# Two transformer blocks on one core: new bank use, a tail in halves and a new order of stages in the end of the kernel

## What was changed

In the final stretch alone, stage `b` of pairs 1 and 3 writes its scores to the `turn_ps` banks, and stage `s` of pairs 5 and 7 to the `score_ps` banks; the waits for free banks are written for any user of either pair. At the end, the reciprocal and the product behind the last `y` run in two halves of the tokens; the second half of `op1` waits for its own half and writes to a `turn_ps` bank, the sum is taken for each half, and each half is stored by a DMA of its own. The orders of the last pass and of the final stretch are new on TensorE, ScalarE, VectorE and GpSimd. (SyncE follows TensorE's order.) The texts of the first and the steady pass are wrapped differently, with the same words. The new orders of the last pass on ScalarE and GpSimd are left out here.

```diff
@@ -85,113 +85,119 @@
...
     "tensor": {
...
         "last": """
-            ln1b ln1a rt1 score:2 gate score rt2 tr1 norm norm:2 norm:1 up gate:1 score:3 turn q1 k1 score:1 norm:3
-            score:4 down score:5 norm:4 turn:2 turn:1 up:1 score:6 turn:3 gate:2 score:7 v1 w1 w1:1 w1:2 norm:5 w1:3
-            up:2 l1 norm:6 turn:4 h1 score:8 value down:1 turn:5 norm:7 gate:3 norm:8 turn:6 score:9 norm:9 score:10
-            turn:7 down:2 score:11 turn:8 norm:10 value:1 score:12 norm:11 turn:9 h1:1 h1:2 score:13 norm:12 gate:4
-            b turn:10 up:3 turn:11 score:14 turn:12 score:15 norm:13 value:2 norm:14 b:1 norm:15 turn:13 up:4 b:2
-            turn:14 gate:5 h1:3 turn:15 b:3 mp down:3 value:3 b:4 up:5 m down:4 gate:6 b:5 up:6 gate:7 up:7 s b:6
-            down:5 op0 s:1 mp:1 b:7 down:6 down:7 s:2 +ln1a y s:3 +ln1b m:1 w2 +tr1 s:4 y:1 s:6 +q1 +k1 +l1 s:5 y:2
-            s:7 +w1 y:3 +w1:3 +w1:2 +w1:1 op1
+            ln1a norm:4 gate ln1b rt1 score:2 norm score score:3 tr1 score:4 l1 norm:1 up turn gate:1 q1 rt2
+            k1 score:8 h1 norm:2 turn:2 score:5 up:1 down norm:11 h1:2 score:1 norm:3 turn:3 gate:2 score:6
+            v1 turn:1 w1 w1:2 w1:1 turn:4 score:7 w1:3 turn:7 score:10 up:2 score:11 norm:13 norm:7 norm:8
+            value h1:3 h1:1 down:1 gate:3 score:13 turn:6 down:2 turn:5 score:12 gate:4 norm:10 turn:8
+            turn:10 norm:12 b norm:9 value:1 turn:9 up:3 score:15 score:9 norm:15 turn:14 turn:11 mp value:2
+            b:1 turn:12 mp:1 up:4 norm:5 b:2 turn:13 gate:5 b:3 down:3 turn:15 norm:6 up:5 b:4 value:3
+            gate:7 m norm:14 down:4 s score:14 b:5 gate:6 up:7 up:6 b:6 down:5 s:1 b:7 down:6 op0 s:2 down:7
+            y s:3 m:1 w2 +tr1 s:4 y:1 s:6 +ln1b +q1 +k1 s:7 y:2 +w1:3 +l1 +w1:1 s:5 y:3 +w1 +ln1a +w1:2 op1
         """,
         "final": """
-            h1:2 h1:3 v1 fetch h1 mp b b:1 w2 quant:5 b:2 b:4 ymx mp:1 h1:1 qmax b:5 m quant b:3 b:7 s fetch:1 b:6
-            s:3 s:2 s:1 quant:3 m:1 y s:4 y:1 quant:1 s:5 s:7 y:2 quant:2 s:6 quant:6 quant:7 y:3 op1 quant:4
+            b:3 v1 b b:4 h1:3 b:2 mp b:1 w2 m s:3 b:5 fetch:1 fetch h1:1 quant b:6 s:1 qmax b:7 s:2 h1 y
+            quant:3 quant:5 s ymx m:1 s:7 h1:2 y:1 s:6 s:5 s:4 y:2 quant:1 y:3 quant:6 quant:4 quant:7
+            quant:2 op1 mp:1
         """,
     },
     "scalar": {
...
         "final": """
-            h1:2 h1:1 h1 h1:3 m quant:1 quant s s:1 s:2 quant:4 m:1 quant:2 s:6 quant:3 s:4 s:5 quant:6 quant:7 s:7
-            quant:5 s:3
+            h1:2 h1:3 h1:1 h1 m s s:2 s:6 s:3 m:1 s:7 quant:3 s:5 quant:5 s:4 quant:7 quant:2 s:1 quant
+            quant:6 quant:1 quant:4
         """,
     },
     "vector": {
...
         "last": """
-            score:1 ln1a score gate rt1 ln1b rt2 score:2 norm tr1 up score:3 gate:1 norm:1 score:4 norm:2 score:5
-            norm:3 down up:1 score:6 norm:5 gate:2 v1 l1 norm:4 score:7 up:2 norm:6 score:8 score:9 norm:7 down:1
-            norm:8 score:11 gate:3 score:10 down:2 norm:10 norm:9 score:13 score:12 norm:11 norm:12 b up:3 score:14
-            score:15 norm:14 norm:13 b:1 gate:4 norm:15 b:3 up:4 b:2 gate:5 down:3 b:4 up:5 down:4 b:5 gate:6 up:6
-            gate:7 up:7 b:6 down:5 op0 down:6 b:7 down:7 +ln1a +ln1b w2 +tr1 y:1 +l1 y:3 op1
+            ln1a gate rt1 score:1 score ln1b norm score:3 rt2 tr1 up score:2 norm:4 gate:1 norm:7 score:6
+            score:4 up:1 norm:2 down score:7 norm:3 l1 score:8 gate:2 v1 norm:5 score:13 score:9 up:2
+            score:11 norm:1 score:5 norm:10 down:1 norm:8 norm:12 down:2 score:10 score:12 norm:6 gate:3
+            norm:9 b norm:11 score:15 score:14 up:3 norm:14 norm:13 b:3 gate:4 norm:15 b:2 up:4 b:1 gate:5
+            down:3 b:4 up:5 gate:6 down:4 b:5 up:6 gate:7 b:6 down:5 up:7 down:6 b:7 op0 down:7 +ln1a +ln1b
+            +tr1 w2 y:1 +l1 y:3 op1
         """,
         "final": """
-            b:2 v1 b:1 b w2 ymx b:3 b:4 qmax b:5 quant b:6 quant:1 b:7 quant:2 quant:3 y:1 quant:6 quant:5 quant:4
-            y:3 quant:7 op1
+            b:3 b:6 b:4 b:2 b:1 v1 w2 ymx b:7 b b:5 qmax y:1 quant quant:3 quant:4 quant:2 quant:5 y:3
+            quant:1 quant:6 quant:7 op1
         """,
     },
     "gpsimd": {
...
         "final": """
-            h1:1 h1:2 h1 h1:3 mp quant s quant:1 mp:1 s:1 s:2 s:3 quant:5 quant:4 s:4 s:5 s:7 s:6 quant:3 quant:2
-            quant:6 quant:7
+            h1:2 h1:3 h1:1 h1 mp:1 s:1 s:7 mp s:4 s:6 s s:3 s:5 quant:1 s:2 quant:5 quant:3 quant quant:2
+            quant:7 quant:6 quant:4
         """,
     },
 }
@@ -233,6 +239,10 @@
 EARLY = B - 2
 
 
+B_ON_TURN = (1, 3)
+S_ON_SCORE = (5, 7)
+
+
 class Index:
 
 
@@ -265,14 +275,16 @@
         self.banks, self.users = (), ()
 
 
-def banks_of(name, arg):
-
-    if name == "b" or (name == "score" and arg % 2 == 0):
-        return ("score",)
+def banks_of(kind, name, arg):
+
+    if name == "b":
+        return ("turn0", "turn1") if kind == "final" and arg in B_ON_TURN else ("score0", "score1")
+    if name == "score" and arg % 2 == 0:
+        return ("score0", "score1")
     if name == "turn":
         return (f"turn{arg % 2}",)
     if name == "s":
-        return ("turn0", "turn1")
+        return ("score0", "score1") if kind == "final" and arg in S_ON_SCORE else ("turn0", "turn1")
     if name in ("value", "y"):
         return ("value",)
     return ()
@@ -292,7 +304,7 @@
             st.filled = it.at(ROUNDS, use // RING + 1 - ROUNDS * PASS_OF[kind])
             st.before, users[st.bank] = users.get(st.bank), st
             use += 1
-        st.banks = banks_of(st.name, st.arg)
+        st.banks = banks_of(kind, st.name, st.arg)
         st.users = [users.get(b) for b in st.banks]
         for b in st.banks:
             users[b] = st
@@ -620,14 +632,24 @@
                 "op": lambda: (s_x2, ahead(n).at(NT, NT)) if l else (s_acc, n.at(NT * ACC_STEPS, NT * st.place + NT)),
             }[st.name if st.name in ("w1", "w2", "tmx") else st.name.rstrip("01")]()
 
-        def scores_read(st):
-
-            return (s_mx[0], st.n.at(H, st.arg + 2)) if st.name == "score" else (s_mx[1], ahead(st.n).at(H, 2 * st.arg + 2))
-
-        def turned_read(st, bank):
-
-            return (s_ev[0], st.n.at(H, st.arg + 1)) if st.name == "turn" else \
-                (s_ev[1], ahead(st.n).at(H, 2 * st.arg + bank + 1))
+        def pair_of(st):
+
+            return score_ps if st.banks[0].startswith("score") else turn_ps
+
+        def pair_read(st, hp):
+
+            if st.name == "score":
+                return s_mx[0], st.n.at(H, st.arg + hp + 1)
+            if st.name == "turn":
+                return s_ev[0], st.n.at(H, st.arg + 1)
+            return s_mx[1] if st.name == "b" else s_ev[1], ahead(st.n).at(H, 2 * st.arg + hp + 1)
+
+        def free_pair(pe, st):
+
+            found = [(x, hp) for hp, x in enumerate(st.users) if x is not None]
+            last = {x.name: (x, hp) for x, hp in sorted(found, key=lambda y: (y[0].n.off, y[0].arg, y[1]))}
+            for x, hp in last.values():
+                wait(pe, *pair_read(x, hp))
 
         def values_read(st):
 
@@ -719,10 +741,12 @@
                         settle(sp, s_sp)
                     sp.dma_start(y_tiles[:, bass.ds(n.at(NT), NT), :], y_sb).then_inc(s_yw, 16)
                 if name == "op1":
+                    if st.kind == "final":
+                        for t in range(NT):
+                            sp.wait_ge(s_x2, ahead(n).at(NT, t + 1))
+                            sp.dma_start(out_tiles[:, NT * (B - 1) + t:NT * (B - 1) + t + 1, :], x2_sb[:, t:t + 1]).then_inc(s_out, 16)
+                        return
                     wait(sp, s_x2, ahead(n).at(NT, NT))
-                    if st.kind == "final":
-                        sp.dma_start(out_tiles[:, NT * (B - 1):NT * B, :], x2_sb).then_inc(s_out, 16)
-                        return
                     if n.reg is not None:
                         settle(sp, s_sp)
                     sp.dma_start(x2_tiles[:, bass.ds(n.at(NT), NT), :], x2_sb).then_inc(s_x2w, 16)
...
@@ -1173,32 +1197,38 @@
                     l = int(name[2])
                     if first and l == 0:
                         pe.wait_ge(s_wo, 16 * 4 * G4)
+                    halves = l == 1 and st.kind == "final"
                     wait(pe, s_at[l], (n if l == 0 else ahead(n)).at(NK, NK))
                     g = take(st)
                     for t in range(NT):
+                        o = g[:, D * t:D * t + D]
+                        if halves and t > 0:
+                            pe.wait_ge(s_at[1], ahead(n).at(NK, NK + t))
+                            pe.wait_ge(s_ev[1], ahead(n).at(H, H))
+                            o = turn_ps[0][:, 0:D]
                         for q in range(NK):
-                            last = pe.matmul(g[:, D * t:D * t + D], at[l][:, q, P * t:P * t + P], wo_sb[l][:, q, :],
+                            last = pe.matmul(o, at[l][:, q, P * t:P * t + P], wo_sb[l][:, q, :],
```

(126 more changed lines are left out.)

## The computation

```python
xn = layernorm(x)
x = x + attn0(xn) + experts(xn)          # 16 heads of 16 channels; 8 experts, 256 -> 256 -> 256
xn = layernorm(x)
y = gelu(xn @ ternary(W1).T + b1) @ ternary(W2).T + b2      # 256 -> 1024 -> 256
scale = max(abs(y)) / 7 + 1e-8           # over all 8 batches
x = x + attn1(xn) + clip(round(y / scale), -7, 7) * scale
```

## Where the time went without the edit

| what | value |
|---|---|
| time, median of 3 runs (lowest to highest) | 767.87 us (767.48 to 768.92) |
| time of the profiled execution | 767.54 us |
| its span | 765.6 us |
| TensorE matmuls, share of the span | 85% |
| VectorE, ScalarE, GpSimd, share of the span | 74%, 61%, 35% |
| share of TensorE in the chain that ended last | 57% |
| TensorE busy from 640 to 670 us, from 670 to 700 us | 27.86 us, 28.26 us |
| TensorE busy from 748 to 757 us, from 757 to 766 us | 5.69 us, 2.63 us |

### One profiled run, no edit

How to read it: one execution, slowest core, us unless ns; L and a number is a source line. 1 busy time by engine, 2 the same in 40 slices (tenths; PEclk the granted TensorE clock), 3 DMA queues, 4 the chain that set the end, 5 groups by cost and what they waited for, 6 DMA issues and landing times.

```text
span 765.6 us, 19944 instructions
## 1 busy us (share of the span) xinstructions
PE 650.1 (85%) x6455; PEld 482.5 (63%) x6455; DVE 564.8 (74%) x2201; ACT 465.8 (61%) x1223; POOL 268.8 (35%) x386
## 2 busy tenths in 40 slices
PE   1476777989889997999899997999799988999854
PEld 1354565767666775777676776677577766767522
DVE  4479777886688859796779758795879668886364
ACT  2558756955379355965398436946487436954533
POOL 7836541223404241243313331324213341134335
PEclk9979797999999999999999999999999998999969
DMA  7743012301303030301211030302121030300552
GB/s 210 262 127 118 7 62 64 107 6 36 111 5 110 14 110 27 110 0 68 82 55 55 14 110 27 110 14 92 45 78 31 24 114 1 111 3 15 172 173 83
DMA packets 49539, 56.72 MB, mean 74 GB/s; under 512 B 5088, under 2 KB 40032, under 8 KB 49504
## 3 DMA queue, kind: packets, MB, share of 16 engines
q1 hardware_dynamic: 46464, 52.44, 21.4%
q0 software_dynamic: 1056, 2.62, 1.1%
q10 hardware_dynamic: 1984, 1.21, 0.6%
HBM read 33.71 MB, written 22.54 MB: 73 GB/s over the span
## 4 chain that ended last, share of the span: by engine, by line
PE 57%; DVE 14%; ACT 13%; issue 8%; DMA 3%; ACTq 1%; SPq 1%; POOL 1%; DVEq 1%; POOLq 0%
PE gen_ps L1138 16%; PE gen_ps L1149 9%; PE gen_ps L1111 6%; PE value_ps L1253 5%; PE gen_ps L1180 3%; PE gen_ps L1169 3%; ACT probs L1013 3%; ACT hid L1001 3%; PE value_ps L1259 2%; DVE probs L1524 2%; PE score_ps L1193 2%; DVE probs L1549 2%; DMA gu_lo<-x_dram 2%; PE turn_ps L1222 2%; PE turn_ps L1203 1%
## 5 line engine op out<-in xcount | busy, mean ns | idle before, releaser
L856 POOL TENSOR_TENSOR h_lo<-hid,h_hi 128x512 f16<-128x512 f32 x64 | 74.5, 1164 | 280.4 <-ACT h_hi L994 280.4
L1013 ACT ACTIVATE probs<-probs,nmax 128x256 f32<-128x256 f32 (+1 forms) x256 | 113.5, 447 | 25.6 <-DVE nmax L1524 25.1
L1138 PE MATMUL gen_ps<-xe_hi,gu_hi 128*128 128x256 f16 x512 | 101.8, 282 | 2.2 <-issue 2.2
L1138 PE MATMUL gen_ps<-xe_lo,gu_hi 128*128 128x256 f16 x512 | 101.6, 282 | 0.0
L1138 PE MATMUL gen_ps<-xe_hi,gu_lo 128*128 128x256 f16 x512 | 101.5, 281 | 0.0
L1524 DVE CUSTOM_DVE_ANT_0 probs<-score_ps,bias 128x256 f32<-128x256 f32 (+1 forms) x256 | 79.4, 352 | 16.1 <-PE score_ps L1195 15.4
L1538 DVE CUSTOM_DVE_ANT_0 junk<-score_ps,bias 128x256 bf16<-128x256 f32 (+1 forms) x256 | 76.0, 354 | 20.5 <-PE score_ps L1195 17.8
L1041 ACT ACTIVATE et<-turn_ps 128x384 f32<-128x384 f32 x128 | 55.7, 489 | 46.9 <-PE turn_ps L1228 42.9
L990 ACT ACTIVATE tanh_sb<-gen_ps 128x512 f32<-128x512 f32 x64 | 37.9, 591 | 70.9 <-PE gen_ps L1138 70.9
L1549 DVE TENSOR_SCALAR probs<-probs,rsum 128x256 f32<-128x256 f32 (+1 forms) x256 | 76.4, 341 | 4.5
L865 POOL TENSOR_SCALAR_AFFINE_SELECT et<-et 128x256 f32<-128x256 f32 x128 | 50.8, 419 | 67.5 <-ACT et L1041 67.4
(11 more groups left out here) (210 smaller groups left out, 1640.3 us busy)
## 6 DMA issues: line engine op xcount, KB each, us to landing
scr_q<-parts SPq DMA_DIRECT2D x32, 256.0 KB, 2.8
scr_k<-parts SPq DMA_DIRECT2D x32, 256.0 KB, 3.0
q_stack<-scr_q SPq DMA_DIRECT2D x64, 128.0 KB, 3.0
k_stack<-scr_k SPq DMA_DIRECT2D x64, 128.0 KB, 3.1
x<-in_x SPq DMA_DIRECT2D x8, 256.0 KB, 2.7
y_dram<-yx_sb SPq DMA_DIRECT2D x7, 256.0 KB, 2.1
x_dram<-yx_sb SPq DMA_DIRECT2D x7, 256.0 KB, 2.2
out_dram<-gu_hi SPq DMA_DIRECT2D x7, 256.0 KB, 2.2
```

What stands on the lines that cost most here:

```text
L856: pool.tensor_tensor(h0_lo[:, e], hid0[:, e], h0_hi[:, e], ALU.subtract).then_inc(s_h0l, 1)
L1013: last = act.activation(probs[:, k, lo:hi], probs[:, k, lo:hi], ACT.Exp, scale=-1.0, bias=nmax[:, k, j:j + 1], accum_out=esum[:, k, j:j + 1])
L1138: last = pe.matmul(g[:, S * f:S * f + S], w[:, st.arg, m, k, cols], xx[:, k, :], start=(i == 0), stop=(i == len(terms) - 1))
```

## Forecast, written ahead of the run

After 721 us, engines waiting for each other in a chain were taken as the bound. Final stretch 5.3 + 1.5 + 0.5 - 2.6 = 4.7 us, plus last pass 0.4, gave -5.1 us: 762.8 us, between 758.0 and 767.3.

## Measured

The edit saved 0.54% of the run time.

The changed kernel takes 763.03 us (median of 9 runs, 761.34 to 766.23) against 767.48 us (9 runs, 763.40 to 771.61). The ratio is 0.9946, with a 95% interval from 0.9923 to 0.9970: faster by about 4.1 us by the ratio (the medians differ by 4.45 us), inside the predicted range.

The account below looks back on a forecast made before the run.

Parts of the forecast that it names:

- The exponentials start 5.3 us earlier: Final stretch: five score pairs go ahead of the feed-forward's 5.33 us of matmuls, so the first exponential starts 5.3 us earlier.
- Masks without adds between them, and both bank pairs late, give 2.0 us: Final stretch: GpSimd's mask chain loses two quantisation adds, 1.5 us; using both bank pairs late saves perhaps 0.5 us.
- Seven adds behind the last mask cost 2.6 us net: Kernel's end: seven adds instead of four follow the last mask; three extra cost about 3.7 us, less 1.10 us GpSimd idle.
- The halved division and projection are mostly hidden: Kernel's end: the final addition waits for all GpSimd adds, so halving division and projection mostly does not show.
- The new last pass gives 0.4 us: Last pass, TensorE mostly busy: the earlier split of the transposed input gains 0.4 us, with a wide margin.
- The feared loss of 7 us: Last pass: strongest way to the other side, new order starves TensorE by some 7 us, for 770 us; slower given 0.07.
- A low clock may move onto the value products: Final stretch: TensorE's half-clock period, 736 to 748 us before, may move onto the value products, losing 2 to 3 us.

## Looking back

### Why the prediction was right in sum and wrong in two of its terms

The kernel became 4.1 us faster (ratio 0.9946). In the profiles, the final stretch starts its exponentials 7.1 us earlier, and the new last pass saves some 1.6 us, but the quantisation behind the last mask gives 6.9 us back. The forecast of 5.1 us came near by luck: it put the loss behind the last mask 4.3 us too low, and what made up for it was the last pass, 1.2 us better than forecast, and 1.7 us from the clock that TensorE was granted in the execution that was profiled. The measured parts add up to 3.7 us. (Times along the kernel are counted from the first score pair of the final stretch; the other kernels named are the changed one with one thing altered.)

- *The exponentials start 5.3 us earlier.* Right, in cause and size. The profiles show 7.1 us (17.57 to 10.46 us after the first score pair), but about 1.7 us of that goes with the clock: the feed-forward product took 5.33 us in the profile before and 3.67 us in the one after. In two altered kernels that start alike (the last division and projection in one piece, or the adds cut short) the product took 5.33 us, and the first exponential came at 12.13 us, 5.4 us earlier than before. Both parts of the change are needed: with the product back behind the second score pair the exponentials came 3.2 us later and the ratio was 0.9989; with all score pairs in one pair of banks they came 2.3 us later, the product's own length taken off, and the ratio was 0.9978.
- *Masks without adds between them, and both bank pairs late, give 2.0 us.* First exponential to last mask fell by 1.6 us (17.53 to 15.96).
- *Seven adds behind the last mask cost 2.6 us net.* This is the step that failed: last mask to last add grew by 6.9 us, from 6.04 to 12.90. The forecast took three more adds from GpSimd's row alone, 3.7 us, and struck off the 1.10 us that GpSimd had idled before the last one. The adds took 4.5 us more (9.5 against 5.0), and GpSimd's idle time between them did not vanish but grew to 3.4 us. VectorE prepares each batch with a clip and a subtraction. Once both engines have little more than quantisation left, the clip of the next batch (0.41 us) starts just before an add, the subtraction falls under the add and takes 1.37 us instead of 0.49, and the next add can't start before that is done: batches follow each other every 1.74 us. At one place VectorE's last division and its product (2.5 us) stand between two batches, and GpSimd idles 1.97 us. With the adds cut to 32 of 256 columns the subtractions went back to 0.49 us (median) and the kernel to 0.9892, though that leaves out most of the adds' own time as well. The exclusion alone is not the whole pace: without the clip, VectorE ran ahead, four adds followed each other every 1.28 us, and last mask to last add took 9.5 us.
- *The halved division and projection are mostly hidden.* Right: with both in one piece the ratio was 0.9948, and the final addition waited 1.47 us for GpSimd either way. The halved division even costs a little: GpSimd idled 1.97 us behind it, and 1.72 us behind the one in one piece.
- *The new last pass gives 0.4 us.* Too small: with the old one the kernel took 0.9972 of the time before, and the pass was 1.6 us longer in the traces (91.7 us on average of two kernels against 90.1 of six). Which of its many moves did it was not tried. The feared loss of 7 us did not come.
- *A low clock may move onto the value products.* It did, in part: the first of them took 1.51 us for 16 matmuls where a later one took 0.86, with a granted clock of 0.72 from 730 to 736 us. First exponential to last mask became shorter all the same.

How the 4.1 us divide in a typical execution stays open. The times give half of them to the last pass, with overlapping intervals; in the traces the final stretch gained 2.1 us where the product took 3.67 us (44.62 to 42.52 us), and 0.7 us where it took 5.33 (43.92 us, with the division and projection in one piece).

The Trainium skill, in "SBUF — State Buffer", section "Who interferes with whom", says of VectorE in a 2-port mode, which by the same section `tensor_scalar` can enter, and GpSimd: "Whoever issues first gets the shared pair for the whole instruction; the other **fully blocks** (not throttle)." The trace agrees in the main: the subtraction that began at 747.98 us in the changed kernel, 0.29 us into an add of 1.37 us, lasted 1.37 us, till 0.29 us after the add's end. These 0.29 us are less than the 0.49 us that it takes alone, so the trace doesn't show that all of it waited, and it doesn't show the mode. VectorE's division, which reads PSUM, took 1.76 us under adds (before, at 757.71) and where no add ran (at 750.39). The same section of the Trainium skill has it that a VectorE instruction with at most one SBUF input, outside the 2-port modes, does not contend with GpSimd.

### What to carry to other kernels

When work is gathered at the end, price it by the pair of engines that pass it on, not by one engine's row: look for an instruction whose duration changes when the other engine is busy. An earlier start of a chain is worth only what the tail behind it does not take back; here the tail took back 6.9 us of 8.7. With most of the adds' columns left out the kernel took 4.1 us less again, so the next gain is to be looked for there. Before two profiles are compared, see whether the same matmuls took the same time in both; here one product took 3.67 or 5.33 us, and that alone moved the exponentials by 1.7 us. Before a split into halves is built, see what the last addition waits for.
